# One head's PSUM units shifted by a pair, four small moves between engines, and one reordered copy in a four-layer graph kernel

## The chip, the cores and the metric

The kernel runs on one Trainium2 chip with 8 cores. Each core computes one graph of the batch of 8 on its own, and the cores exchange nothing. A time is the device time of the slowest core in microseconds. A core has five engines that run their own instruction streams side by side: TensorE (PE, matrix products into PSUM), VectorE (DVE), ScalarE (ACT), GpSimd (POOL) and SyncE (SP, which here issues every DMA). They are ordered only by semaphores.

## What is computed

Per graph there are 1024 nodes with 128 features in `x` and a weighted adjacency `adj` of 1024 x 1024, where zero means no edge. Each of four graph layers adds to `x` what it makes of the normalised `x`:

```python
h = maximum(layernorm(x), 0);  x = x + GIN(h, adj)          # (1+eps)h + adj@h, then a two-layer MLP
h = maximum(layernorm(x), 0);  x = x + GCN(h, adj)          # D^-1/2 (adj+I) D^-1/2 h W^T, relu
h = maximum(layernorm(x), 0);  x = x + attention(h, adj)    # 8 heads, score + W_e*adj, masked softmax
h = maximum(layernorm(x), 0);  x = x + GAT(h, adj)          # 4 heads
# GAT: coefs = a*softmax(leaky(f1[i]+f2[j]) masked by adj) + (1-a)*softmax(adj); mean of elu(coefs@fts + b + h)
```

The GCN layer needs the sum of every adjacency row (its degree). The attention layer needs, ahead of the softmax, the maximum of every row of masked scores, for each head. The GAT layer needs `softmax(adj)` times `h`, called `caT` below, and a factor `rho` per node and head, that reaches all partitions by a DMA through DRAM.

## The kernel before, in words

The 1024 nodes are T = 8 tiles of 128. `adjN` holds the adjacency by rows, `adjT` by columns, 8 tiles each, both in SBUF for the whole run. PSUM is used as four units U[0] to U[3] of 128 x 1024 f32. The table `uses` gives each product its unit and its turn; PE waits on `free[unit]` ahead of a turn (`wait_free`), and the reader gives the unit back (`freed`). The order of the instructions on each engine is written out by hand, one block of code for each engine. An engine stops at a semaphore wait, and what stands behind it in its block waits too.

These stages meet the change, in order of time (microseconds of the profiled span):

- **Degrees and second layer norm (25 to 41).** The sums of the adjacency rows go to `asum`: rows 0, 1, 2 and 7 by `sum_row` on DVE (L1198), rows 3 to 6 by `row_sum` on ACT (L546, `ACT_ROWS`). `degrees(g)` (L1207) forms degrees, POOL takes the power -1/2 (`degree_power`, L453), DVE goes on with `inverse_degrees` (L1216) and `coefficients(1, g, with_degree=True)` (L1145); ACT then writes the normalised tiles (`normalise`, L523; tiles 6 and 7 are DVE's, `last_tiles`), and PE sums them over the graph in `aggregate(1)` (L762), tile by tile. DVE then takes the maximum of each adjacency row (`max_row`, L1202). POOL, behind its powers, writes the masks of rows 0 to 3 (`mask`, L458).
- **Third layer norm (52 to 60).** The groups of tiles are (0,4), (4,8). For each, DVE forms `statistics`, POOL the power (`norm`, L448), DVE `coefficients`. DVE writes mask 4 in between (`meanwhile`) and masks 5 and 6 behind it (L1285, L1286).
- **Row maxima (63 to 123).** For each head h PE forms the scores of 8 tiles. Two of a head's tiles (t = 0, 1) are read by DVE itself (`direct_max`, L1315). For the other six PE adds the mask, ACT copies the unit to SBUF (`to_sbuf`), and DVE folds the copies (`fold`, L1301). `MAX_UNITS` (L71) is the unit of each of the 64 tiles in order: 2, 1, then 2, 1, 0, 3 over and over. Two further bf16 parts of q and k are made from units 3 and 0 in between (`take_out`, L870; `k_bits` on DVE, L1288; `q_bits` on ACT, L609). After head 5 the first half of the maxima is turned through unit 2 (`turn_shifts(0)` on PE, `shift_row(0)` on ACT, L570).
- **Scores, softmax and weighted sum (123 to 203)**, then the projection (to 210).
- **Start of the GAT layer (210 to 239).** PE sums `softmax_adj(j)` for j = 0 to 7 (L1033) between `features(t)` (L1042), turns `rhoN` (L1072), and later forms `base(0)` and `base(1)` (L1080), which need `caT`. ACT forms `td`, `dj` and `rhoN` (L687 to L689), copies the turned `rho` to `rho_rows` (L692), and SP sends it to DRAM and back to all partitions (L425, L430). ACT scales what arrives (`scaled_rho`, L696), DVE makes the first tile of weights from it (L1504) and only then empties the PSUM units of `features(6)` and `features(7)` (L1498). `base(1)` lies in the unit that `features(6)` held.
- **Weighted sums of the GAT layer (239 to 299):** `weigh` (L1090), 512 matmul records back to back.

## Time and profile before

| | |
|---|---|
| time, median of 3 runs | 307.55 us (307.31 to 307.65) |
| the profiled execution | 307.45 us |
| its span, slowest core (core 4) | 305.7 us; cores 303.2 to 305.7 us |
| granted TensorE clock, mean by core | 0.995 to 0.998 |
| busy: PE, DVE, ACT, POOL | 282.2 (92%), 254.7 (83%), 225.8 (74%), 128.9 us (42%) |
| chain that ended last | PE 40%, DVE 40%, issue 10%, DMA 5%, ACT 2%, POOL 1% |

The span runs from the first to the last instruction of the slowest core; 1.75 us of the profiled execution's time lie outside it. "Busy" is an average over stages with different limits. The chain of work that ended last tells which engine's work each stage waited for. The timeline gives each instruction with its start, its duration and, in brackets, how long its engine stood idle ahead of it and what ended that.

### The profile page before, as it was taken

What the parts mean: (1) busy time and instruction counts of PE and PEld (TensorE: products, weight loads), DVE (VectorE), ACT (ScalarE), POOL (GpSimd) and SP (SyncE); (2) the same over time, 40 slices, a digit from 0 to 9 for tenths busy, and PEclk for the clock granted to TensorE, in tenths of its full rate; (3) what the DMA queues carried; (4) which work ended last, traced back from release to release, by engine and by line L of the source; (5) the groups of instructions that cost most, each with busy time, mean ns of one, the idle gap of its engine ahead of it and who ended that gap; (6) DMA issues with size and microseconds to landing.
All of it is one profiled execution on the core that took longest, in us unless ns stands there. A gap on an engine that the chain in (4) does not pass through costs nothing.

```text
span 305.7 us, 4410 instructions; the slowest of 8 cores (303.2 to 305.7 us)
## 1 busy us (share of the span) xinstructions
PE 282.2 (92%) x1604; PEld 158.4 (52%) x1604; DVE 254.7 (83%) x427; ACT 225.8 (74%) x277; POOL 128.9 (42%) x75
## 2 busy tenths in 40 slices
PE   7999999889999899788998999999998999999992
PEld 7456548534444346511111111157643879999992
DVE  2727899886999999999999999976344979999975
ACT  1766668667997896588888888977687766979612
POOL 1592499330000000799998889993940000000000
PEclk9999999999999999999999999999999999999998
DMA  6999600015799300000000000000004600000001
GB/s 161 342 302 340 225 0 3 0 25 211 112 131 132 41 3 0 3 3 0 0 2 1 0 0 2 1 0 2 0 2 101 175 0 2 1 2 2 0 2 70
DMA packets 7098, 18.34 MB, mean 60 GB/s; under 512 B 914, under 2 KB 1458, under 8 KB 7074
## 3 DMA queue, kind: packets, MB, share of 16 engines
q1 hardware_dynamic: 7076, 18.06, 24.0%
q8 instruction: 13, 0.21, 0.3%
q14 instruction: 9, 0.07, 0.1%
HBM read 15.70 MB, written 2.13 MB: 58 GB/s over the span
## 4 chain that ended last, share of the span: by engine, by line
PE 40%; DVE 40%; issue 10%; DMA 5%; ACT 2%; POOL 1%; SPq 1%; DVEq 0%; POOLq 0%; ACTq 0%
PE U L1091 18%; DVE ring L1369 10%; DVE ring L1312 7%; DVE U L1320 6%; DVE adjN L1369 5%; PE U L776 4%; PE U L1038 3%; DVE stat L1204 3%; DMA adjT<-adj_cols 3%; PE U L753 2%; PE U L1087 2%; DMA misc<-scratch_rho 2%; POOL stat L451 1%; PE U L913 1%; PE U L1044 1%
## 5 line engine op out<-in xcount | busy, mean ns | idle before, releaser
L1091 PEld LDWEIGHTS U<-stacks,ring 128*128 128x128 f32 x512 | 57.6, 192 | 1.4 <-issue 1.2
L1091 PE MATMUL U<-stacks,ring 128*128 128x129 f32 x512 | 57.7, 275 | 0.0
L470 POOL TENSOR_SCALAR m<-adjT 128x1024 f32<-128x1024 f32 x8 | 29.1, 3635 | 54.4 <-DVE mneg L1330 53.2
L531 ACT ACTIVATE ring<-U 128x1024 bf16<-128x1024 f32 x48 | 45.5, 1027 | 7.5 <-PE U L918 3.6
L1369 DVE SCALAR_TENSOR_TENSOR ring<-pm,col,U 128x1024 f32<-128x1024 f32 x40 | 48.3, 1274 | 0.1
L640 ACT ACTIVATE ring<-ring 128x1024 f32<-128x1024 f32 x40 | 42.3, 1057 | 6.2 <-DVE ring L1369 1.5
L753 PE MATMUL U<-stacks 97*128 97x512 bf16 x120 | 36.3, 384 | 8.3 <-DVE ring L1369 5.2
L913 PE MATMUL U<-adjN,misc 128*128 128x512 bf16 x128 | 35.5, 379 | 2.6 <-DVEq L1293 1.5
L1312 DVE TENSOR_TENSOR ring<-ring 128x1536 bf16<-128x1536 bf16 (+2 forms) x40 | 29.6, 755 | 1.9 <-ACT ring L531 1.3
L776 PE MATMUL U<-adjT,hN 128*128 128x512 f32 x64 | 30.0, 598 | 1.0 <-ACT hN L526 0.7
L753 PEld LDWEIGHTS U<-stacks 97*128 97x128 bf16 x120 | 6.8, 97 | 45.3 <-DVE ring L1369 29.2
L918 PE MATMUL U<-adjN,identB 128*128 128x512 bf16 x96 | 28.6, 379 | 0.0
L1369 DVE SCALAR_TENSOR_TENSOR adjN<-pm,col,U 128x1024 f32<-128x1024 f32 x20 | 24.3, 1273 | 0.0
L931 PE MATMUL U<-ring,va 128*32 128x512 f32 x176 | 23.4, 605 | 0.2 <-ACT ring L645 0.2
L640 ACT ACTIVATE adjN<-adjN 128x1024 f32<-128x1024 f32 x20 | 21.1, 1057 | 2.7 <-DVE adjN L1369 0.3
L913 PEld LDWEIGHTS U<-adjN,misc 128*128 128x128 bf16 x128 | 11.7, 98 | 19.6 <-DVE mx L1320 3.2
L799 PE MATMUL U<-ident 128*128 128x128 f32 x142 | 19.9, 295 | 1.6 <-POOL ident L444 1.6
L1504 DVE SCALAR_TENSOR_TENSOR ring<-stacks,td,adjT 128x1024 f32<-128x1024 f32 x16 | 19.8, 1276 | 1.4 <-ACT stacks L704 1.4
L475 POOL TENSOR_TENSOR pm<-m,adjT 128x1024 f32<-128x1024 f32 x8 | 19.0, 2378 | 3.9 <-DVEq L1359 3.5
L799 PEld LDWEIGHTS U<-ident 128*128 128x128 f32 x142 | 19.1, 211 | 2.2 <-POOL ident L444 1.6
L476 POOL TENSOR_TENSOR pm<-m,adjT 128x1024 f32<-128x1024 f32 x8 | 19.1, 2381 | 0.0
L508 POOL TENSOR_TENSOR adjT<-adjT,caT 128x1024 f32<-128x1024 f32 x8 | 18.7, 2387 | 0.1
(189 smaller groups left out, 458.1 us busy)
## 6 DMA issues: line engine op xcount, KB each, us to landing
adjT<-adj_cols SPq DMA_DIRECT2D x8, 512.0 KB, 10.7
adjN<-adj_rows SPq DMA_DIRECT2D x8, 512.0 KB, 17.8
stacks<-scratch_qk_parts SPq DMA_DIRECT2D x12, 256.0 KB, 13.7
scratch_qk_parts<-misc SPq DMA_DIRECT2D x2, 768.0 KB, 4.8
misc<-scratch_rho SPq DMA_DIRECT2D x3, 512.0 KB, 7.1
late_sb<-late SPq DMA_DIRECT2D x1, 900.0 KB, 19.9
xin<-x_tiles SPq DMA_DIRECT2D x2, 256.0 KB, 5.7
tmpT<-scratch_rho SPq DMA_DIRECT2D x1, 512.0 KB, 10.0
```

Of the source, the lines that this page charges most:

```text
L470: nc.gpsimd.tensor_scalar(m0[:, :], adjT[:, j, :], 0.0, MASKED, ALU.is_equal, ALU.mult).then_inc(m0_ready, 1)
L531: freed(nc.scalar.activation(dst, u[:, :], ACT.Copy), *key)
L640: nc.scalar.activation(score_tile(n), score_tile(n), ACT.Exp).then_inc(weights, 1)
L753: last = pe.matmul(half(u, i), lhsT, half(rhs, i), start=True, stop=True)
L776: last = pe.matmul(half(u, k), hN[:, m, :], half(adjT[:, m, :], k), start=(m == 0), stop=(m == T - 1 and k == 0), skip_group_check=True)
L799: pe.matmul(out, ident[:, :], ident[:, :], start=True, stop=True)
L913: last = pe.matmul(half(u, i), parts[:, 0, 0, t * P:(t + 1) * P], half(kh[h], i), start=True, stop=t < DIRECT)
L918: last = pe.matmul(half(u, i), identB[:, :], half(maskN[t], i), start=False, stop=True)
L931: last = pe.matmul(pv[32 * h4:32 * h4 + 32, k * HALF:(k + 1) * HALF], va[:, j, HG * g + h4, :], half(score_tile(b * HG + h4), k), start=(j ...
L1091: return pe.matmul(acc_of(h, t), ring[:, j, t * P:(t + 1) * P], vals[:, j, h, :], start=(j == 0 and t in (0, 3, 6)), stop=(j == T - 1), sk ...
L1312: ins = V.tensor_tensor(f[:, :, 0:width], f[:, :, 0:width], f[:, :, width:2 * width], ALU.max)
L1369: ins = V.scalar_tensor_tensor(score_tile(n), pm[:, bass.ds(sign[h] + (j % 2) * 2 * N, N)], wabs[:, h:h + 1], u[:, :], ALU.mult, ALU.add)
```

## The change

1. `MAX_UNITS`: the first four of the 64 tiles now take units 2, 1, 2, 1 and the cycle 2, 1, 0, 3 starts two tiles later, so that each later tile has the unit that its second predecessor had.
2. Row 7's sum moves from DVE to the end of ACT's row sums. DVE's `max_row(0)` moves ahead of `degrees(2)`, which now waits for five sums of ACT.
3. The third layer norm has the groups (0,4), (4,6), (6,8); mask 4 on DVE stands behind both groups' statistics and the second group's coefficients; POOL has three powers.
4. Mask 6 moves from DVE to POOL, behind its powers and ahead of the memsets of `adjN`; it waits for masks 4 and 5 and for six of ACT's sums of exponentials. DVE's mask 7 waits for it.
5. In the GAT layer ACT forms `rhoN` ahead of `td` and `dj`, and all six remaining `penalty` operations follow the copy of `rho_rows`. PE turns `rhoN` ahead of `softmax_adj(5)`.
6. ACT copies `caT` (`softmax(adj)` times `h`) ahead of the first `scaled_rho`, not behind it.

```diff
--- before.py
+++ after.py
@@ -37,10 +37,10 @@
     HT = T // 2
 
     LN_ACT = T - 2
-    THIRDS, HALVES = [(0, 2), (2, 4), (4, 8)], [(0, 4), (4, 8)]
-    LN_GROUPS = [THIRDS, THIRDS, HALVES, THIRDS]
-    ACT_ROWS = (3, 4, 5, 6)
-    POOL_MASKS = 4
+    THIRDS = [(0, 2), (2, 4), (4, 8)]
+    LN_GROUPS = [THIRDS, THIRDS, [(0, 4), (4, 6), (6, 8)], THIRDS]
+    ACT_ROWS = (3, 4, 5, 6, 7)
+    POOL_MASKS, LATE_MASK = 4, 6
     WARM = (11, 2, 14, 8, 4, 9, 3)
     assert D == P and NH == 2 and H == 8 and T == 8 and H3 == 4
 
@@ -68,7 +68,7 @@
     use(3, "q", 1)
 
     DIRECT = 2
-    MAX_UNITS = [2, 1] + [[2, 1, 0, 3][n % 4] for n in range(H * T - 2)]
+    MAX_UNITS = [2, 1, 2, 1] + [[2, 1, 0, 3][n % 4] for n in range(H * T - 4)]
 
     def max_order(h):
         return [0, 2, 3, 4, 1, 5, 6, 7] if h else [0, 2, 1, 3, 4, 5, 6, 7]
@@ -345,7 +345,7 @@
             if t < POOL_MASKS:
                 eng.wait_ge(pool_mask, t + 1)
             else:
-                eng.wait_ge(mask_ready, t - POOL_MASKS + 1)
+                eng.wait_ge(*((pool_mask, POOL_MASKS + 1) if t == LATE_MASK else (mask_ready, (4, 5, 7).index(t) + 1)))
 
         def wait_normalised(eng, i, t):
 
@@ -490,8 +490,11 @@
             degree_power(2)
             for t in range(POOL_MASKS):
                 mask(t)
-            for g in range(2):
+            for g in range(3):
                 norm(2, g)
+            pool.wait_ge(mask_ready, 2)
+            pool.wait_ge(adj_sum, LATE_MASK)
+            nc.gpsimd.tensor_scalar(maskN[LATE_MASK], adjN[:, LATE_MASK, :], 0.0, MASKED, ALU.is_equal, ALU.mult).then_inc(pool_mask, 1)
             pool.wait_ge(k_part, 1)
             for h in range(1, H):
                 wait_mask(pool, h)
@@ -589,6 +592,7 @@
             row_sum(5)
             normalise(1, 1, x)
             row_sum(6)
+            row_sum(7)
             normalise(1, 2, x)
             for t in range(5):
                 exp_sum(t)
@@ -683,14 +687,14 @@
             for j in range(EARLY):
                 penalty(j)
             nc.scalar.activation(vals[:, :, :, P], one.unsqueeze(1).to_broadcast([P, T, H3]), ACT.Copy).then_inc(ones_col, 1)
+            wait_read(act, "f12")
+            nc.scalar.activation(rhoN[:, :, :].rearrange("p h t -> p t h"), f1x[:, :, :], ACT.Exp, scale=-(1.0 - LEAK)).then_inc(rho_small, 1)
             wait_read(act, "f2b")
             nc.scalar.activation(td[:, :, :], f2m[:, :, :], ACT.Exp)
             nc.scalar.activation(dj[:, :, :], f2m[:, :, :], ACT.Exp, scale=LEAK).then_inc(decays, 1)
-            nc.scalar.activation(rhoN[:, :, :].rearrange("p h t -> p t h"), f1x[:, :, :], ACT.Exp, scale=-(1.0 - LEAK)).then_inc(rho_small, 1)
-            penalty(EARLY)
             u = wait_full(act, "rho")
             freed(nc.scalar.activation(rho_rows, u[0:H3 * T, 0:P], ACT.Copy), "rho")
-            for j in range(EARLY + 1, T):
+            for j in range(EARLY, T):
                 penalty(j)
 
             def scaled_rho(h, j):
@@ -719,11 +723,10 @@
                         freed(ins, "acc", h)
                 ins.then_inc(scaled, 1)
 
+            act.wait_ge(tile_used, W0)
+            freed(nc.scalar.activation(caT[:, :], U[2][:, :], ACT.Copy), "ca")
             for h in range(H3):
                 for j in range(T):
-                    if (h, j) == (0, 1):
-                        act.wait_ge(tile_used, W0)
-                        freed(nc.scalar.activation(caT[:, :], U[2][:, :], ACT.Copy), "ca")
                     if h >= 2 and j == 3:
                         elu_exp(h - 2)
                     scaled_rho(h, j)
@@ -1066,10 +1069,10 @@
             made("f2t")
             filled(pe.matmul(u[:, 0:H3], f2top.to_broadcast([H3, P]), ident[0:H3, 0:H3], start=True, stop=True), "f2b")
             features(2)
-            softmax_adj(5)
             u = wait_free("rho")
             pe.wait_ge(rho_clipped, 1)
             filled(pe.transpose(u[0:H3 * T, 0:P], rhoN[:, :, :].rearrange("p h t -> p (h t)"), ident[:, :]), "rho")
+            softmax_adj(5)
             features(3)
             for j in range(6, T):
                 softmax_adj(j)
@@ -1162,9 +1165,11 @@
                 ready(1)
                 coefficients(i, 0)
                 statistics(i, 1, src)
+                statistics(i, 2, src)
+                coefficients(i, 1)
                 if meanwhile:
                     meanwhile()
-                coefficients(i, 1)
+                coefficients(i, 2)
                 last_tiles(i, src)
 
             def half_nodes(u):
@@ -1208,7 +1213,7 @@
 
                 c = slice(*THIRDS[g])
                 if g:
-                    dve.wait_ge(plain_sum, (0, 1, 4)[g])
+                    dve.wait_ge(plain_sum, (0, 1, 5)[g])
                 own(V.tensor_scalar(deg[:, c], asum[:, c], 1.0, None, ALU.add))
                 V.tensor_scalar(degc[:, c], deg[:, c], 1e-30, None, ALU.max).then_inc(deg_ok, 1)
                 own(V.tensor_scalar(deg[:, c], deg[:, c], 0.0, None, ALU.is_gt))
@@ -1249,9 +1254,8 @@
             inverse_degrees(1)
             coefficients(1, 1, with_degree=True)
             statistics(1, 2, x)
-            sum_row(7)
+            max_row(0)
             degrees(2)
-            max_row(0)
             inverse_degrees(2)
             coefficients(1, 2, with_degree=True)
             last_tiles(1, x)
@@ -1264,6 +1268,8 @@
                 dve.wait_ge(adj_sum, t)
                 if t == POOL_MASKS:
                     dve.wait_ge(pool_mask, t)
+                elif t == LATE_MASK + 1:
+                    dve.wait_ge(pool_mask, POOL_MASKS + 1)
                 else:
                     dve.wait_ge(mask_ready, t - POOL_MASKS)
                 V.tensor_scalar(maskN[t], adjN[:, t, :], 0.0, MASKED, ALU.is_equal, ALU.mult).then_inc(mask_ready, 1)
@@ -1283,7 +1289,6 @@
             dve.wait_ge(k_half, 1)
             own(V.tensor_copy(parts[:, 1, 0, 0:HALF], U[uses[("k", 0)][0]][:, 0:HALF]))
             mask(5)
-            mask(6)
 
             def k_bits(k):
                 u = wait_full(dve, "k", k)
```

## Rows read from the trace of the kernel before

**Rows 1.** Busy time by engine: columns PE, PEld, DVE, ACT, POOL, in us.
```profile
239.40:298.90 59.50, 59.50 (x513) 57.59 (x512) 52.86 (x60) 39.88 (x56) 0.00 (x0) 1.00 0.05 15
```

**Rows 2.** Timeline of DVE, second layer norm; columns: start, us, instruction, idle before.
```profile
37.10 0.17 DVE L1213 TENSOR_SCALAR stat<-stat 128x4 f32<-128x4 f32 x1
...
38.70 0.79 DVE L1219 TENSOR_TENSOR stat<-stat 128x4 f32<-128x4 f32 x1
...
39.73 0.16 DVE L1150 SCALAR_TENSOR_TENSOR stat<-mv,stat 128x4 f32<-128x4 f32 x1
```

**Rows 3.** Timelines of ACT, POOL and PE over the same stretch.
```profile
35.11 1.04 ACT L548 ACTIVATE ring<-adjN 128x1024 f32<-128x1024 f32 x1
36.05 0.19 ACT L548 ACTIVATION_READ_ACCUMULATOR ring<-adjN 128x1 f32 x1
...
38.44 3.64 POOL L463 TENSOR_SCALAR mask<-adjN 128x1024 bf16<-128x1024 f32 x1
...
40.53 1.98 PE L776 MATMUL U<-adjT,hN 128*128 128x512 f32 x4 [0.51 <-ACT hN L526]
```

**Rows 4.** Timeline of all engines: an early mask on POOL, DVE beside it.
```profile
14.85 3.65 POOL L470 TENSOR_SCALAR m<-adjT 128x1024 f32<-128x1024 f32 x1
15.03 0.90 DVE L1191 TENSOR_SCALAR col<-col 128x8 f32<-128x8 f32 x1
```

**Rows 5.** Timelines of DVE and POOL: two-tile statistics, third layer norm.
```profile
28.82 0.49 DVE L1137 BATCH_NORM_STATS2 st<-x 128x6 f32<-128x128 f32 x2
...
57.13 0.69 DVE L1269 TENSOR_SCALAR adjN<-adjN 128x1024 bf16<-128x1024 f32 x1
58.73 0.16 DVE L1150 SCALAR_TENSOR_TENSOR stat<-mv,stat 128x4 f32<-128x4 f32 x1 [0.90 <-POOL stat L451]
...
29.98 0.70 POOL L451 TENSOR_TENSOR stat<-stat,col 128x2 f32<-128x2 f32 x1 [2.65 <-DVE stat L1143]
...
53.85 1.04 POOL L451 TENSOR_TENSOR stat<-stat,col 128x4 f32<-128x4 f32 x1 [0.33 <-DVE stat L1143]
57.30 1.39 POOL L451 TENSOR_TENSOR stat<-stat,col 128x4 f32<-128x4 f32 x1 [2.42 <-DVE stat L1143]
```

**Rows 6.** Timelines of DVE and PE, row maxima of head 0.
```profile
67.79 0.14 DVE L1320 DVE_READ_ACCUMULATOR2_ANT mx<- 128x1 f32 x1
...
69.12 0.60 PE L913 MATMUL U<-adjN,misc 128*128 128x512 bf16 x2 [1.50 <-DVEq L1293]
```

**Rows 7.** Timelines of ACT, PE and DVE at the end of head 5.
```profile
105.56 0.26 ACT L572 ACTIVATE mrow<-U 32x128 bf16<-32x128 f32 x1
...
105.07 1.02 PE L913 MATMUL U<-adjN,misc 128*128 128x512 bf16 x4
...
106.46 1.22 DVE L1320 CUSTOM_DVE_ANT_0 U<-U,mask 128x1024 f32<-128x1024 f32 x1
```

**Rows 8.** Chain that ended last, start of the GAT layer; columns: start, us, what.
```profile
224.70 1.72 PE U L1038 x4
...
228.24 5.10 DMA misc<-scratch_rho
...
233.42 1.15 ACT stacks L704
234.57 0.92 ACT caT L726
...
235.74 3.67 PE U L1087 x8
239.41 5.36 PE U L1091 x48
```

**Rows 9.** Timelines of ACT, PE and DVE over the same stretch.
```profile
224.58 0.24 ACT L689 ACTIVATE rhoN<-f1x 128x32 f32<-128x32 f32 x1
...
231.52 2.93 PE L1044 MATMUL U<-late_sb,hT 128*128 128x512 f32 x6
...
235.87 1.28 DVE L1437 TENSOR_TENSOR stacks<-U,small_sb 128x512 f32<-128x512 f32 x2
```

## The prediction

> **What bounds the kernel now.** I read the chain that ended last first, then the timelines of the five places the diff touches. The chain is one line of waits from the first instruction to the last, so an edit counts only where it shortens this line, or lengthens another past it. It runs on VectorE (DVE) through the row maxima and the scores, and on TensorE (PE) from 239.4 to 298.9: there PE is busy for all of 59.50 us at full clock [rows 1], and the whole last stage simply starts when it can. So any microsecond won ahead of 239.41 is won at the end, if the stages between hand it on. DVE is busy without a gap worth naming in most of 41 to 195, and hands on shifts one to one. All sums below are made against the profiled execution (307.45 us, span 305.7); the median of the runs is 307.55, 0.10 above it, and I apply the change in time to the median.
>
> **Row 7's sum on ScalarE (part 2).** It takes a 1.2 us reduction off DVE, but `max_row(0)` only moves into its place, and DVE then waits. ACT's sum of row 6 is one activation and one accumulator read, 35.11 to 36.24 [rows 3], 1.13 us; row 7's follows at 36.28 and ends at 37.41. Behind it on ACT stands the normalisation of tiles 4 and 5, which waits for later coefficients anyway, so ACT itself pays nothing. DVE sees the fifth sum at 37.5. The first two steps of `degrees(2)` end at 37.9 where the second ended at 37.27 before [rows 2]: 0.62 later. POOL's power, and the mask that POOL starts right behind it, move by the same: mask 0 from 38.44 [rows 3] to 39.06. `inverse_degrees(2)` can start at 39.09; before it started at 38.70, held up behind `max_row(0)`.
>
> Now the price that decides. `inverse_degrees` is a tensor-tensor on 128x4 elements. Such an instruction should take 0.16 us, but here it took 0.79 and ended at 39.49 [rows 2], 1.05 us after POOL's mask began at 38.44 [rows 3]. The same shows early in the run: a 128x8 operation of DVE, started 0.18 us behind POOL's mask operation at 14.85, took 0.90 and ended 1.08 us after that start [rows 4]. So a mask on POOL shuts out such DVE operations for about its first 1.05 us, and not for the rest of its 3.64. In the changed kernel `inverse_degrees` (39.09) and the mask (39.06) start together. If the small one slips in first, the next product (`rstd` by `dinv`, also a tensor-tensor) meets the closed door and ends at 39.06 + 1.05 = 40.11; the last coefficient (0.20 behind it, 0.16 long) ends at 40.3. Before it ended at 39.89 [rows 2]. That is +0.43. If the first one is shut out too, it is +0.6; if neither is, the coefficient ends at 39.64, -0.25. PE's tile 4 already waited 0.51 us for it [rows 3], so all of it goes to PE, to the last tiles, and to the seven row maxima that run on DVE without a break up to 50.3. I take **+0.43**, bounds -0.25 to +0.6. POOL's four masks now end 0.6 later, at 54.1, and the first power of the next norm, at 53.85 before [rows 5], would come at 54.28: just enough room, no cost.
>
> By the Trainium skill, page "SBUF — State Buffer", section "Who interferes with whom", a VectorE instruction with two SBUF inputs and a GpSimd instruction share a port pair that the first one holds for its whole instruction. The trace agrees that one is shut out, but measures 1.05 us of 3.64. What the whole-instruction rule would give is the last rival below.
>
> **Third layer norm in three groups, mask 4 behind the statistics (part 3).** Statistics of two tiles take from 28.82 to the start of POOL's power at 29.98, 1.16 us, and the power of two tiles 0.70, against 1.04 for four [rows 5]. From 55.63 on: group (4,6) has its power at 57.5, group (6,8) asks for its power at 57.78. Tiles 4 and 5 so get coefficients 1.1 us earlier than before (58.73 [rows 5]); ACT's copy of the turned first half stands ahead of them, which leaves 0.4 to 0.5. But mask 4 now runs on DVE from 57.70 to 58.39, on top of POOL's second power. Before, it lay from 57.13 to 57.82 on the power that started at 57.30, and that took 1.39 in place of 1.04 [rows 5]: 0.35 lost, as if POOL needed the port from 57.47 on. The same arithmetic (57.95 to 58.39) gives 0.70 + 0.44, a power that ends at 58.92, and coefficients at 58.96, 0.23 behind the 58.73 of before. Tiles 6 and 7 end 0.23 later, but PE has tiles 4 and 5 behind it by then and needs two transposes, not three. I take **+0.1**, bounds -0.25 to +0.25.
>
> **Mask 6 on POOL (part 4).** It takes 0.7 us off DVE at 61.2. DVE there was ready for the second half of k at 62.25, within 0.05 of PE, so without the mask DVE is early and the gain is nothing; it covers the 0.23 above. POOL starts it when mask 5 is done and ends some 3.6 us later, at about 65.3. Behind it on POOL stand the memsets of the key rows, which began at 63.7, and behind these SP's seven small DMAs for heads 1 to 7: all 1.7 us later. PE needs the first one only for head 1, at 71.3, and mask 6 itself at about 70. Cost **0**; if this cover were gone, up to 1.
>
> **Head 0's units (part 1).** Ahead of the fifth tile PE waited 1.50 us, up to 69.12, for unit 0 and the third part of k that DVE copied out of it [rows 6]. With the new table this tile takes unit 2. That was given back by DVE's second direct maximum, whose accumulator read ends at 67.93 [rows 6]; PE starts at 68.0. Its sixth tile takes unit 1, free since 67.8, its seventh unit 0, free at 69.1 when PE wants it at 69.7. ACT's copies, the first fold and head 1's first maximum follow 1.12 us earlier; mask 7 on DVE ends at 70.0, just ahead of the fold at 70.1. From there the heads are paced by DVE, and it keeps the lead: **-1.1**, bounds -0.6 to -1.2.
>
> **The price after head 5.** The first half of the maxima is still turned through unit 2, but that unit is now the one of head 6's first tile, not its third. PE has to wait until ACT has copied `mrow`, which ends at 105.82, behind three unit copies; before, it went on at 105.07 in another unit [rows 7]. So it starts at 105.9; two products take 0.60 [rows 6] and the hop to DVE about 0.2: DVE starts at 106.7, not 106.46 [rows 7]. PE then is 0.8 behind where it was, and 0.56 to 1.0 ahead of DVE at the next direct maxima, so it is paid once: **+0.25**, bounds 0 to +0.6. At the end of head 7 the units are also others, but DVE's folds last to 123.6 either way.
>
> **Start of the GAT layer (parts 5 and 6).** Before: `rhoN` (224.58 [rows 9]) behind `td` and `dj`; then PE's `softmax_adj(5)`, 1.72 us from 224.70, ahead of turning it; then the round through DRAM, whose broadcast took 5.10 from 228.24 and let ACT start at 233.42; then ACT's `caT` copy behind `scaled_rho` [rows 8]. `rhoN` now comes 0.4 earlier, and PE turns it at 224.8 in place of 226.4: the DRAM round lands at 231.9, 1.5 earlier. PE idles 0.25 for it, and `softmax_adj(5)` to (7) end 0.23 later, at 231.9. Then a new chain is last: ACT's `caT` copy from 232.0, `scaled_rho` 0.92 behind it [rows 8] at 232.93 (before 233.42), DVE's first tile from 234.2 to 235.4, then DVE empties `features(6)`, half of the 1.28 of the pair [rows 9], by 236.1. PE ends its features at 234.45 + 0.1 [rows 9], does `base(0)` (half of 3.67 [rows 8], some 1.75) and has to wait for nothing: `base(1)` from 236.25, and the weighted sums from 238.0 where they started at 239.24 to 239.41: **-1.2**, bounds -0.5 to -1.7. The whole 1.5 of the DMA is not won, nor the 3.67 of the base products, since half of these still wait for DVE. The six penalties that now stand behind the `rho_rows` copy on ACT end at 231.2, ahead of all this.
>
> **Sum:** +0.43 + 0.1 + 0 - 1.1 + 0.25 - 1.2 = -1.5. Span 305.7 to 304.2, time 307.55 to **306.0 us**.
>
> **The rivals.** (a) The door is open: the small DVE operations slip past POOL's mask and its second power, parts 2 and 3 give -0.25 and -0.2 in place of +0.53, and the time is 305.0. For it: the two starts lie 0.03 apart. Against: two such instructions stand in a row. (b) The GAT start gains only 0.5, because ACT or DVE hold `caT` or `features(6)`: 306.7. (c) Head 0's gain is eaten by another wait, the late key rows behind POOL's mask 6 or the unit of `mrow`: 307.1. (d) Both (b) and (c), so that the edits only move waits: 307.5, no change. (e) On the other side: POOL's mask 0 holds the port for its whole 3.64 us. Then the product `rstd` by `dinv` ends at 39.06 + 3.64 + 0.2 = 42.9 and the coefficient at 43.1, 3.2 later than before in place of 0.43: 306.0 + 2.8 = **308.8**. It decides from a hold of about 2.6 us on. The 0.79 and 0.90 of [rows 2, 4] speak against it. This is what the Trainium skill's rule on "SBUF — State Buffer" would make of this change.
>
> **How the numbers follow.** Chances: forecast 0.42, (a) 0.20, (b) 0.14, (c) 0.10, (d) 0.05, (e) 0.05, others 0.04. Forecast, (a), (b) and part of (c) lie more than 0.2% (0.6 us, about what a measurement of this kernel tells from no change) below 307.55: 0.80. Within 0.2%: most of (c), and (d), 0.13. Slower: (e) and half of the others, 0.07. The range 304.6 to 307.2 holds the forecast, (a), (b) and (c) with the bounds of their terms.
>
> **What would show it.** The coefficient of tiles 4 to 7 at 40.3 (39.6 in (a), 43.1 in (e)); a 128x4 or the product behind it near 0.8 us; the second two-tile power near 1.1 us; PE's wait in head 0 gone down to 0.4, and head 1's first maximum 1.1 nearer to the start of head 0; a wait for ACT of about 0.8 ahead of head 6; the base products split, with the weighted sums starting some 1.5 us earlier than 239.4 in all plus or minus what the first parts give. The forecast is wrong if the weighted sums no longer run back to back, or if the broadcast, alone on the queue as before, takes other than 5.1 us.

## The result, and the profile after

The changed kernel takes 307.31 us, median of 21 runs, against 307.61 us for 21 runs of the kernel before on the same chip. The ratio is 0.9982, with a 95% interval of 0.9974 to 0.9990: 0.55 us faster, and 0.18% is inside what the prediction called no change. The forecast was 306.0 us, range 304.6 to 307.2, so 307.31 lies outside the range. Three of these 21 executions and one of the 21 of the kernel before were disturbed and took 324 to 340 us; here and in the experiments the medians hold such executions, while the ratios, the counts and every number "without a drop" leave them out (here the medians would be 307.03 and 307.58, the 0.55 us of the ratio).

The profiled execution took 307.56 us, with a span of 305.8 us on the slowest core. From its page, the busy times, the granted TensorE clock in 40 slices, and the chain by engine:

```profile
PE 283.4 (93%) x1599; PEld 160.3 (52%) x1604; DVE 254.0 (83%) x427; ACT 226.8 (74%) x279; POOL 133.0 (43%) x77
...
PEclk9999999999999999799999999999999999999998
...
PE 46%; DVE 38%; issue 8%; ACT 4%; POOL 2%; DVEq 0%; POOLq 0%; ACTq 0%
```

DMA has gone from the chain (5% before) and PE has grown from 40% to 46%. The clock row has one 7, in the slice from 122 to 130 us (the 8 at the end comes behind PE's last products, and every core has it). From the view of the cores (span and mean granted clock):

```profile
core 1: 304.5 us, clock 0.994
...
core 4: 305.8 us, clock 0.991
...
core 6: 304.6 us, clock 0.996
core 7: 303.1 us, clock 0.997
```

Before, core 4 had 305.7 and core 6 303.2; the median was 305.1. After, six cores stand between 304.4 and 304.6, and six of the eight have become faster. Core 6, the fastest before, has become slower, and core 4, at the lowest clock, stands where it stood. So the profile says two things at once: most cores gained, and the one that sets the time lost its gain. To see where, I cut each core's timeline at the same marks. All times are differences between two instruction starts on core 4, and the last column is the mean over the cores.

| stage, from mark to mark | core 4 before | core 4 after | change | predicted | change on the mean core |
|---|---|---|---|---|---|
| statistics of the 2nd norm to the first step after lin1 | 16.13 | 16.70 | +0.57 | +0.43 | +0.57 |
| to the second half of k | 11.98 | 12.14 | +0.16 | +0.1 | +0.16 |
| head 0's first direct maximum to head 1's | 9.43 | 8.29 | -1.14 | -1.1 | -1.14 |
| to head 6's first direct maximum | 33.09 | 33.38 | +0.29 | +0.25 | +0.29 |
| to the first score | 17.13 | 17.16 | +0.03 | 0 | +0.03 |
| first to last score | 71.83 | 73.02 | +1.19 | 0 | -0.19 without core 4 |
| last score to the products for f1, f2 | 22.21 | 22.21 | 0 | 0 | 0 |
| to the start of the weighted sums | 21.61 | 20.66 | -0.95 | -1.2 | -0.31 |
| weighted sums to the end | 60.77 | 60.77 | 0 | 0 | 0 |
| sum | | | +0.15 | -1.5 | -0.6 |

Core 4 also started 0.07 later and spent 0.01 more between two marks of the table, which gives the 0.23 by which its last product ended later (300.24 against 300.01). All terms of the forecast but the last came out to within 0.15. Two things broke the sum: a stage that nobody touched, and the last term, which is a third as large on the mean core.

**The norms.** VectorE and GpSimd around the second norm's last group, core 4 (columns as before: start, duration, engine, line, operation, tiles, and in brackets the idle time and its releaser):

```profile
37.53 0.17 DVE L1217 TENSOR_SCALAR stat<-stat 128x4 f32<-128x4 f32 x1 [0.40 <-ACT ring L551]
...
39.10 1.03 DVE L1224 TENSOR_TENSOR stat<-stat 128x4 f32<-128x4 f32 x1 [1.12 <-POOL stat L456]
40.17 0.16 DVE L1152 TENSOR_TENSOR stat<-stat 128x4 f32<-128x4 f32 x1
40.36 0.16 DVE L1153 SCALAR_TENSOR_TENSOR stat<-mv,stat 128x4 f32<-128x4 f32 x1
```

```profile
39.08 3.64 POOL L463 TENSOR_SCALAR mask<-adjN 128x1024 bf16<-128x1024 f32 x1
...
57.43 0.70 POOL L451 TENSOR_TENSOR stat<-stat,col 128x2 f32<-128x2 f32 x1 [1.90 <-DVE stat L1146]
58.42 1.14 POOL L451 TENSOR_TENSOR stat<-stat,col 128x2 f32<-128x2 f32 x1 [0.29 <-DVE stat L1146]
```

The fifth row sum released DVE at 37.53 and POOL's mask began at 39.08, as forecast (37.5 and 39.06). The 128x4 product at 39.10 took 1.03 us and ended at 40.13, 1.05 behind the start of the mask; of the two bounds this is the one for "the first is shut out too". It stands for the 0.79 of [rows 2]. The second two-tile power took 1.14 in place of 0.70: mask 4, on DVE at that time, cost it 0.44, the figure worked out from the 1.39 of [rows 5].

**Head 0 and the turn after head 5.** PE in head 0 and ahead of head 6, and DVE's first maximum of head 6:

```profile
68.79 0.61 PE L916 MATMUL U<-adjN,misc 128*128 128x512 bf16 x2 [0.36 <-DVE mx L1325]
```

```profile
105.64 1.02 PE L916 MATMUL U<-adjN,misc 128*128 128x512 bf16 x4 [1.27 <-ACT mrow L575]
```

```profile
106.42 1.23 DVE L1325 CUSTOM_DVE_ANT_0 U<-U,mask 128x1024 f32<-128x1024 f32 x1 [0.21 <-PE U L916]
```

PE's wait of 1.50 [rows 6] is down to 0.36, and head 1 begins 1.14 nearer to head 0. The new wait of 1.27 for ACT's `mrow` stands where the prediction put it, with the size of +0.29 on DVE.

**The scores.** PE on core 4 around the second turn of the maxima, and beside it what the granted clock and the engines did from 126 to 130 us on cores 1 and 4 (window, its length, busy time and count of PE, PEld, DVE, ACT, POOL; then the granted clock, the DMA share, GB/s):

```profile
123.66 0.27 PE L896 MATMUL U<-ident,mneg 128*32 128x128 f32 x1 [0.56 <-issue]
124.92 0.60 PE L756 MATMUL U<-stacks 97*128 97x512 bf16 x2 [0.99 <-DVE ring L1374]
125.36 0.83 PE L802 MATMUL U<-ident 128*128 128x128 f32 x6
126.11 0.92 PE L756 MATMUL U<-stacks 97*128 97x512 bf16 x2
126.83 1.48 PE L802 MATMUL U<-ident 128*128 128x128 f32 x6
128.11 1.06 PE L756 MATMUL U<-stacks 97*128 97x512 bf16 x2
128.96 1.18 PE L802 MATMUL U<-ident 128*128 128x128 f32 x6
129.97 0.60 PE L756 MATMUL U<-stacks 97*128 97x512 bf16 x2
```

```profile
126.00:130.00 4.00, 3.92 (x26) 2.86 (x26) 4.00 (x4) 3.60 (x4) 3.92 (x3) 1.00 0.01 4
...
126.00:130.00 4.00, 4.00 (x19) 3.17 (x19) 3.08 (x4) 3.17 (x3) 3.92 (x3) 0.57 0.01 2
```

```profile
123.58 4.86 DVE L1374 SCALAR_TENSOR_TENSOR ring<-pm,col,U 128x1024 f32<-128x1024 f32 x4
129.37 3.81 DVE L1374 SCALAR_TENSOR_TENSOR ring<-pm,col,U 128x1024 f32<-128x1024 f32 x3 [0.92 <-PE U L756]
133.34 1.28 DVE L1374 SCALAR_TENSOR_TENSOR ring<-pm,col,U 128x1024 f32<-128x1024 f32 x1 [0.16 <-PE U L756]
```

Six products of L802 took 0.83 us at 125.36 and 1.48 at 126.83; two score products took 0.60 at 124.92 and 1.06 at 128.11. The granted clock of the stretch is 0.57 on core 4, between the two levels (1 is 2.4 GHz, 0.5 is 1.2 GHz), and 1.00 on core 1: core 4 ran at the lower one for about 3.4 us (0.43 of 4.00 us lost at half the clock). DVE, which sets the pace of the scores and ran from 123.6 without a gap, waited 0.92 us at 129.37 and 0.16 at 133.34, and its lead never comes back. Ahead of the drop PE stood idle for 0.56 and 0.99 us around the turned maxima. It stood so on all eight cores, also on those whose clock stayed up, and before the change, here core 4 of that kernel:

```profile
123.66 0.27 PE L893 MATMUL U<-ident,mneg 128*32 128x128 f32 x1 [0.57 <-issue]
124.92 0.60 PE L753 MATMUL U<-stacks 97*128 97x512 bf16 x2 [0.99 <-DVE ring L1369]
```

**The GAT start.** PE, ACT and the queue of SP on core 4:

```profile
226.17 0.27 PE L1074 MATMUL U<-ident,rhoN 128*32 128x128 f32 x1 [0.30 <-DVE rhoN L1460]
...
236.04 3.60 PE L1090 MATMUL U<-m,caT 128*128 128x512 f32 x8
239.47 5.52 PE L1094 MATMUL U<-stacks,ring 128*128 128x129 f32 x48
```

```profile
226.48 0.27 ACT L696 ACTIVATE mrow<-U 32x128 f32<-32x128 f32 x1 [0.63 <-PE U L1074]
...
233.47 1.02 ACT L727 ACTIVATE caT<-U 128x1024 f32<-128x1024 f32 x1 [1.04 <-PE U L1041]
234.39 2.18 ACT L708 ACTIVATE stacks<-misc,dj 128x1024 f32<-128x1024 f32 x2
```

```profile
228.16 4.98 SPq L430 DMA_DIRECT2D misc<-scratch_rho  x3
```

The copy to `rho_rows` comes 7.67 behind the first f1/f2 product, 8.94 before; the forecast wanted 1.5, the trace gives 1.27. The first `scaled_rho` comes 0.92 behind the `caT` copy, as forecast, and waits for the broadcast no more. The base products take 3.60 in one piece, without the 1.28 of idle time that stood ahead of them before:

```profile
235.74 3.67 PE L1087 MATMUL U<-m,caT 128*128 128x512 f32 x8 [1.28 <-ACT caT L726]
```

The forecast had them split in two by a wait for `features(6)`; they aren't. From the turn of `rhoN` at 226.17 to the weighted sums PE has no idle time any more.

### The profile page after: what moved, and what is told of

The parts are those of the page before. It is cut to its first block, busy times and chain, and to the rows that moved or that the text cites. A ratio compares the mean times of both kernels' runs of the same rounds, so it can differ in the third digit from the quotient of the medians.

```text
span 305.8 us, 4410 instructions; the slowest of 8 cores (303.1 to 305.8 us)
## 1 busy us (share of the span) xinstructions
PE 283.4 (93%) x1599; PEld 160.3 (52%) x1604; DVE 254.0 (83%) x427; ACT 226.8 (74%) x279; POOL 133.0 (43%) x77
## 4 chain that ended last, share of the span: by engine, by line
PE 46%; DVE 38%; issue 8%; ACT 4%; POOL 2%; DVEq 0%; POOLq 0%; ACTq 0%
PE U L1094 18%; DVE ring L1374 8%; DVE ring L1317 7%; DVE U L1325 6%; DVE adjN L1374 5%; PE U L779 5%; PE U L802 4%; PE U L1041 4%; PE U L756 3%; DVE stat L1209 3%; PE U L1090 2%; PE U L1047 1%; PE U L916 1%; ACT ring L663 1%; POOL stat L451 1%
## 5 line engine op out<-in xcount | busy, mean ns | idle before, releaser
L802 PE MATMUL U<-ident 128*128 128x128 f32 x142 | 21.4, 309 | 1.6 <-POOL ident L444 1.6
L802 PEld LDWEIGHTS U<-ident 128*128 128x128 f32 x142 | 20.8, 226 | 2.6 <-POOL ident L444 1.6
L451 POOL TENSOR_TENSOR stat<-stat,col 128x2 f32<-128x2 f32 (+1 forms) x12 | 10.2, 853 | 22.1 <-DVE stat L1146 22.1
```

Of the source, the lines that this page charges most:

```text
L802: pe.matmul(out, ident[:, :], ident[:, :], start=True, stop=True)
```

## The experiments

All ratios are against the kernel before on the same chip. A "drop" is a core in one execution whose mean granted clock is 0.9925 or less; in the profiled executions every such core shows one stretch at the lower level ahead of the last 10 us, and no other core does; it lies in the place shown above except on two cores of run 11, where it lies at 58 to 62 us. In the executions that weren't profiled the place isn't known.

**1. The kernel before against itself.** No edit.

> The kernel before once more, for the clock of each core in every execution. Theory 1 (the change brings the clock drop between 126 and 130 us): 307.6 us, ratio 1.000, no core below a mean clock of 0.993 in any undisturbed execution, against 13 of 144 core records of the changed kernel. Theory 2 (that drop belongs to the stage and to every kernel of this family): the same 307.6, but about 1 core record in 11 at a mean clock of 0.991 or lower.

308.41 us against 308.33, ratio 0.9989 (0.9962 to 1.0016). Drops: 2 of 64. Its cores took 20.25 to 21.67 from the f1/f2 products to the weighted sums, the same spread as in the profile of before.

**2. The GAT start alone (parts 5 and 6).**

```diff
+            wait_read(act, "f12")
+            nc.scalar.activation(rhoN[:, :, :].rearrange("p h t -> p t h"), f1x[:, :, :], ACT.Exp, scale=-(1.0 - LEAK)).then_inc(rho_small, 1)
             wait_read(act, "f2b")
...
-            penalty(EARLY)
...
+            act.wait_ge(tile_used, W0)
+            freed(nc.scalar.activation(caT[:, :], U[2][:, :], ACT.Copy), "ca")
             for h in range(H3):
...
             features(2)
-            softmax_adj(5)
             u = wait_free("rho")
...
+            softmax_adj(5)
             features(3)
```

> The kernel before with parts 5 and 6 alone (rhoN first, turned ahead of softmax_adj(5); caT copied ahead of the first scaled_rho). The weighted sums should start 20.64 us after the f1/f2 products on every core, against 20.1 to 21.7 before, which gives the slowest core -1.0: 306.6 us, ratio 0.9968. Nothing ahead of 224 us changes, so theory 1 expects no clock drop near 126; if the tail gain were hidden elsewhere, the ratio would be 1.000.

307.76 us, ratio 0.9984 (0.9970 to 0.9998). The weighted sums start 20.64 behind the f1/f2 products on every core. Drops: 6 of 96. The profiled execution has one, on core 5, in the same place:

```profile
126.00:130.00 4.00, 4.00 (x20) 3.17 (x19) 3.14 (x3) 3.60 (x4) 3.92 (x2) 0.62 0.01 2
```

Nothing ahead of 224 us differs from the kernel before, so the edit can't have brought it. Executions without any drop (7 of 12) have a median of 307.48 against 307.91 for the kernel before (15 of 25): -0.43 us, between the 0.31 that the mean core has to gain and the 0.97 of core 4 of [rows 8] (21.61 to 20.64). The stage came out as expected, the time did not: 1.0 was expected from the slowest core.

**3. Head 0's units alone (part 1).**

```diff
-    MAX_UNITS = [2, 1] + [[2, 1, 0, 3][n % 4] for n in range(H * T - 2)]
+    MAX_UNITS = [2, 1, 2, 1] + [[2, 1, 0, 3][n % 4] for n in range(H * T - 4)]
```

> The kernel before with part 1 alone (PSUM units one pair later). From head 0's first maximum to head 1's: 8.3 us, not 9.43; the wait for the copy of mrow ahead of head 6 gives back 0.29. The scores so start 0.83 earlier in every core. Theory 1 with the units as the cause of the clock drop: executions without it at 306.8 us, those with it at about 307.9, and about 1 core record in 11 with it. Theory 1 with another cause: all at 306.8, ratio 0.9973.

307.64 us, ratio 0.9978 (0.9950 to 1.0005). The two stages are 8.29 and 33.38, the other stages stand as in the kernel before. Drops: 10 of 80. Without drops 306.81 (only 3 of 10 executions) against 307.91, which is -1.10; the mean core without a drop took 304.36 against 305.04, -0.68. The stage marks ask for -0.85, between the two.

**4. Row 7's sum alone (part 2).**

```diff
-    ACT_ROWS = (3, 4, 5, 6)
+    ACT_ROWS = (3, 4, 5, 6, 7)
...
-                    dve.wait_ge(plain_sum, (0, 1, 4)[g])
+                    dve.wait_ge(plain_sum, (0, 1, 5)[g])
...
-            sum_row(7)
-            degrees(2)
             max_row(0)
+            degrees(2)
```

> The kernel before with part 2 alone (row 7 summed on ScalarE). inverse_degrees meets POOL's mask 0 and takes about 1.03 us, the coefficients of tiles 4 to 7 come 0.55 later, and everything behind is later by that: 308.15 us, ratio 1.0018. If the port were not the cause, the coefficients would come 0.25 earlier and the time would be 307.3. A clock drop near 126 in some cores would put the cause of it on a shift in time and not on the units.

308.89 us, ratio 1.0005 (0.9983 to 1.0027), where 1.0018 was expected. Drops: 5 of 64. The stage takes 16.69, the 128x4 product 1.03:

```profile
39.01 1.03 DVE L1220 TENSOR_TENSOR stat<-stat 128x4 f32<-128x4 f32 x1 [1.12 <-POOL stat L456]
```

Without drops 308.44 (only 3 of 8 executions) against 307.91, +0.53; the mean core +0.44. The ratio alone can't tell this from nothing; the stage, 16.13 before, can. So part 2 only costs. Between the first and the last score this kernel took 71.66 instead of 71.84, though nothing there was changed.

**5. The changed kernel again,** on another chip. No edit.

> The changed kernel once more, on the chip and beside the runs of before that give both a clock record. So far 15 of 264 undisturbed core records of the kernel before have a mean clock of 0.9925 or less, and 13 of 144 of the changed one. Theory 1 (the drop belongs to the stage, the change does not bring it): both kernels show it in 5 to 10 of 100 core records, and executions without it stand 0.9 to 1.1 us apart: ratio near 0.997. Theory 2 (the change makes it likelier): twice as many in the changed kernel on the same chip, and a ratio near 0.998 or above.

307.01 us, ratio 0.9969 (0.9942 to 0.9996). Drops: 5 of 88; without them 306.97. The kernel before beside it: 17 of 240, without them 307.93. So without drops the change is worth 0.96 us.

**6. The changed kernel with PE kept busy around the second turn.** `keep_clock` issues small products whose result nobody reads.

```diff
                         wait_free("maxT", 1)
-                        keep_clock(WARM[5])
+                        keep_clock(11)
                         turn_shifts(1)
+                        keep_clock(4, U[3][:, HALF:HALF + P])
```

> The changed kernel with TensorE kept at work around the second turn of the maxima: 11 products, not 9, ahead of it and 4 behind it, which fill 0.4 of the 0.56 us and 0.9 of the 0.99 us that it idles there. If these idles bring the drop of the granted clock between 125 and 130 us, no core record is at 0.9925 or less and the time is that of the executions without it: about 1.0 us less than the changed kernel in half of the executions, median 0.5 less. If they do not, 5 to 10 of 100 core records show the drop and the time is the changed kernel's.

307.01 us, ratio 0.9961 (0.9942 to 0.9981), and no drop in 96. The median is that of run 5, which had few drops on this chip, and not the 0.5 less that was expected; what went is the drops.

**7. Parts 1, 5 and 6, with the first turn in unit 0.** The turn after head 5 no longer lies in the unit of head 6's first tile.

```diff
+    MAX_UNITS = [2, 1, 2, 1] + [[2, 1, 0, 3][n % 4] for n in range(H * T - 4)]
...
         if h == 5:
-            use(2, "maxT", 0)
+            use(0, "maxT", 0)
... and the edits of run 2
```

> The kernel before with parts 1, 5 and 6 alone, and the first turn of the maxima through unit 0, not 2. Parts 2 to 4 together cost 0.72 in the trace (0.56 for the row sum, 0.16 for the norm), and the wait for the copy of mrow 0.29 of which I expect all back. So 1.0 us less than the changed kernel, about 2.0 less than before: 305.6 where before has 307.6, ratio 0.9935. If the norm's part was worth something in the changed kernel after all, only 0.6 to 0.8 less than it.

307.40 us, ratio 0.9972 (0.9956 to 0.9987). The turn's price is gone: 33.08 to head 6, with head 0 at 8.29. And yet the kernel takes 307.40 where 305.6 was expected, and is slower than run 5: 41 of 88 core records have a drop, at least one in each of the 11 executions; the cores without one took 303.96 on average, against 305.10 for such cores of the kernel before. PE on core 1, one of the cores without a drop, around the second turn:

```profile
123.31 0.27 PE L892 MATMUL U<-ident,mneg 128*32 128x128 f32 x1 [0.97 <-issue]
124.57 0.61 PE L752 MATMUL U<-stacks 97*128 97x512 bf16 x2 [0.99 <-DVE ring L1368]
```

The idle time ahead of the turned maxima had grown from 0.56 to 0.97 us, on all eight cores. Five of the eight cores of this profile have the drop.

**8. The same with PE kept busy** (the edit of run 6 on the kernel of run 7).

> The same with TensorE kept at work as in after_warm. If the idles bring the clock drop, no core record is at 0.9925 or less and the median is that of the executions of mix without the drop, some 0.4 to 0.6 less than the median of mix: ratio about 0.992. If not, the same as mix.

306.20 us, ratio 0.9929 (0.9902 to 0.9956), no drop in 64. PE at the same place:

```profile
122.60 0.27 PE L892 MATMUL U<-ident,mneg 128*32 128x128 f32 x1 [0.53 <-issue]
122.71 1.05 PE L798 MATMUL U<-ident 128*128 128x128 f32 x8
123.86 0.60 PE L752 MATMUL U<-stacks 97*128 97x512 bf16 x2
```

The one gap is 0.53, the other is filled. Runs 7 and 8 differ in this edit alone: 1.2 us on the median, and 41 of 88 against 0 of 64.

**9. The kernel before with PE kept busy** (the edit of run 6 on the kernel before).

> The kernel before with nothing changed but TensorE kept at work around the second turn of the maxima (11 products ahead of it, 4 behind it). If the idles are what brings the clock drop, no core record is at 0.9925 or less, where the kernel before has 32 of 504, and the median falls by 0.2 to 0.4 us, since about 4 in 10 executions of before have a core with the drop: 307.9 against 308.1, ratio 0.999. All of the changed kernel's remaining gain, 0.9 to 1.0, then stays its own. If the ratio were 0.996, the clock and not the edits would be what separates the kernels.

307.83 us, ratio 1.0005 (0.9987 to 1.0022). Drops: 3 of 96, where none was expected; the kernel before beside it had 12 of 136. The edit by itself brings nothing here: without drops the medians are 307.75 and 307.74. The executions with the three drops weren't profiled, so where these lie isn't known. They cost their cores 2.7 to 3.0 us (307.7 to 308.0 against a mean of 305.0), where the drops at the second turn in the profiled executions cost 1.0 to 1.5, so they may be of another kind.

**10. Run 8 with parts 3 and 4, and mask 4 moved behind the last tiles.** The second power then meets no mask on DVE.

```diff
                 statistics(i, 1, src)
-                if meanwhile:
-                    meanwhile()
+                statistics(i, 2, src)
                 coefficients(i, 1)
+                coefficients(i, 2)
                 last_tiles(i, src)
+                if meanwhile:
+                    meanwhile()
... with the third group of part 3 and mask 6 on GpSimd as in part 4
```

> mix_warm (parts 1, 5, 6, first turn through unit 0, TensorE kept at work) with parts 3 and 4 added, but with mask 4 on VectorE behind last_tiles, so that it does not hold the port against POOL's second power. That power should take 0.70, not 1.14, and from the first lin1 step to the second half of k it should be 11.7 to 11.9 us, against 11.98 before and 12.14 in the changed kernel: 0.1 to 0.3 less than mix_warm, 305.9 to 306.1 where before has 308.1. If the mask on the port was not the cause, it is 12.1 again and 0.1 to 0.2 more than mix_warm.

305.37 us (305.32 to 305.99), ratio 0.9922 (0.9908 to 0.9937), no drop in 48. GpSimd on core 4, and two of its cores:

```profile
56.77 0.70 POOL L451 TENSOR_TENSOR stat<-stat,col 128x2 f32<-128x2 f32 x1 [1.90 <-DVE stat L1146]
57.75 0.70 POOL L451 TENSOR_TENSOR stat<-stat,col 128x2 f32<-128x2 f32 x1 [0.29 <-DVE stat L1146]
```

```profile
core 1: 303.5 us, clock 0.996
...
core 5: 302.6 us, clock 0.994
```

Both powers take 0.70. The stage up to k is 11.70: 0.28 less than before, 0.44 less than in the changed kernel. With 302.6 to 303.5 the cores lie within 0.9 us. This version is 2.5 us faster than the kernel before beside it. The changed kernel wasn't run against it on one chip; its own ratios are 0.9982 and, in run 5, 0.9969.

**11. The changed kernel with POOL's first mask held back** until the coefficients of the second norm's last group are made. One execution.

```diff
             degree_power(2)
+            pool.wait_ge(ln_coef, group_number(1, 2))
             for t in range(POOL_MASKS):
```

> The changed kernel with POOL's mask 0 held back until the last coefficient of the second norm is there. If the mask shuts the small operation out, inverse_degrees takes 0.16 and not 1.03, and the first lin1 step comes 0.87 earlier: 15.8 after the last statistics, not 16.69. POOL's four masks then end at about 55.0, the first power of the third norm waits for them some 1.4, and the second half of k is later than in the changed kernel: 29.4 after the last statistics, not 28.83, 0.6 lost in all. If something other than the port holds inverse_degrees, it stays near 1.0 us long.

307.58 us, with drops on three cores. DVE and POOL on core 1:

```profile
39.27 0.16 DVE L1225 TENSOR_TENSOR stat<-stat 128x4 f32<-128x4 f32 x1 [1.12 <-POOL stat L456]
...
39.86 1.43 DVE L1159 TENSOR_SCALAR hN<-x,stat 128x128 f32<-128x128 f32 x2
```

```profile
39.91 3.64 POOL L463 TENSOR_SCALAR mask<-adjN 128x1024 bf16<-128x1024 f32 x1 [0.75 <-DVE stat L1154]
```

The product takes 0.16, not 1.03: it was the mask. But the mask now begins at 39.91 on top of the pair of 128x128 operations, and these take 1.43 in place of 0.60. The stage is 16.64 on the other cores (16.76 on this one), 0.05 better than 16.69, where 15.8 was expected. Up to the second half of k it is 28.8 in both kernels, where a loss of 0.6 was expected. The miss is mine: I had priced the instruction that is freed and not the next one that needs the same access.

**12. The third norm's groups alone (part 3, mask 6 left on DVE).** One execution.

```diff
-    LN_GROUPS = [THIRDS, THIRDS, HALVES, THIRDS]
+    LN_GROUPS = [THIRDS, THIRDS, [(0, 4), (4, 6), (6, 8)], THIRDS]
...
                 statistics(i, 1, src)
+                statistics(i, 2, src)
+                coefficients(i, 1)
                 if meanwhile:
                     meanwhile()
-                coefficients(i, 1)
+                coefficients(i, 2)
```

> The kernel before with part 3 alone (three groups, mask 4 behind both statistics; masks 5 and 6 stay on VectorE). POOL's second power takes 1.14 under mask 4, last_tiles ends 0.2 later, and with mask 6 still on VectorE the second half of k starts 12.2 to 12.3 after the first lin1 step, against 11.98 before and 12.14 in the changed kernel. Read from the marks of each core; the one time says nothing at this size. If it is 12.14 too, mask 6 on POOL bought nothing even here.

307.90 us. GpSimd on core 2:

```profile
57.69 1.14 POOL L451 TENSOR_TENSOR stat<-stat,col 128x2 f32<-128x2 f32 x1 [0.29 <-DVE stat L1143]
```

1.14 again, and the stage takes 12.14, exactly as in the changed kernel and less than the 12.2 to 12.3 expected. So mask 6 on GpSimd neither covered nor cost anything there: its price is the 0 that was forecast, but not for the reason given, since it was to cover 0.23 and covered nothing. Drops on cores 1 and 4.

## Why the prediction missed

**Row sum, +0.43: mis-sized, +0.57.** The step "if the small one slips in first" was the wrong branch. It started 0.02 behind the mask and was shut out until 1.05 behind the mask's start; then the next product took its 0.16. The 1.05 is the figure read from [rows 2, 4], and the bound +0.6 was right.

**Norm in three groups, +0.1: mis-sized, +0.16.** The 0.44 that the second power would lose was right. Run 10 shows that the order of mask 4, not the third group, costs: with the mask last, the three groups (and mask 6 on GpSimd) win 0.28.

**Mask 6, 0.** As said at run 12, the sum was right and its cover wasn't there.

**Head 0, -1.1 and the turn, +0.25: -1.14 and +0.29.** Runs 3 and 7 show each by itself.

**The GAT start, -1.2: this step failed.** It failed in two places. The first is the chain that was to be last, over ACT's `caT` copy, `scaled_rho`, DVE and `base(1)`. What is last is PE by itself, which has no idle time from the turn of `rhoN` on. The forecast let PE's features end 0.1 later than before; counted from the first f1/f2 product they end at 17.39 on core 4, and 16.82 before, 0.57 later. PE idles 0.30 ahead of the turn, because DVE's clip of `rhoN` took 0.38, and the rest of the 0.57 comes with the broken run of products around it. The base products then took 0.2 less than reckoned, which leaves the 0.25 by which the term missed on core 4. That `rho_rows` came 1.27 earlier and not 1.5 cost nothing.

The second place is "the broadcast took 5.10", read from the slowest core and used for the kernel. The fastest core of before, core 6, in its queue and its PE rows, and core 4 in the same view of its queue:

```profile
227.35 4.37 SPq L430 DMA_DIRECT2D misc<-scratch_rho  x3
```

```profile
233.40 3.60 PE L1087 MATMUL U<-m,caT 128*128 128x512 f32 x8
```

```profile
228.24 5.93 SPq L430 DMA_DIRECT2D misc<-scratch_rho  x3
```

On core 6 PE had no wait ahead of the base products. Over the eight cores the stage before was 20.09 to 21.69 long, and on each of them it was 15.7 longer than the time of the broadcast in its queue (4.37 to 5.99), so the broadcast is what spread it. After, it is 20.62 to 20.67. The change took a DMA with a wide spread off the path and left PE's own work, 20.09 with no wait on core 6 of before and 0.58 longer now. Core 4 won 0.95, core 5 1.06, core 6 lost 0.58, and the mean core won 0.31. For the kernel, over the executions of run 2 without a drop, it was 0.43 where 1.2 was forecast.

In the two profiles side by side this fault stays hidden, since it was a slow core that won. From the ends of the weighted sums: the slowest end before is 300.01, after it is 298.97 if core 4 is left out, 1.04 earlier. The executions without any drop say about the same: 306.62 (8 of 18), against 307.61 for all those of the kernel before, which have no record by core on this chip; run 5 has 0.96 with drops left out on both sides. So without drops the change is worth 1.0 us. The way from 1.5 to 1.0 in the profiles: core 4's stages give 0.15 - 1.38 = -1.23, because the sum of norms was 0.20 dearer and the GAT start 0.25 poorer, while the scores gave 0.19 that nobody had forecast; it started 0.08 later; and core 5 is now last, 0.11 behind.

**"PE is busy ... at full clock": the step that was missing.** This was read from 239.4 to 298.9 [rows 1] and then taken for the whole line. Of the 18 executions of the changed kernel 10 have a drop, their median is 307.61, and in 9 of the 10 the slowest core is one with a drop. A drop at the second turn costs its core 1.0 to 1.5 us in the profiled executions (here the 1.38 between 71.64 and 73.02). The median of these 18 is 307.03, between 306.62 and 307.61; the 307.31 is that of all 21. The drops aren't brought by the change: over all runs before has 44 of 640 core records (6.9%), the changed kernel 18 of 232 (7.8%). What the change did is to even out the cores. Before, they were 2.5 us apart, and a drop on a fast core could be hidden. In the changed kernel seven cores end within 0.5 us (core 4 taken without its drop), and a drop on any of them is paid nearly in full. That a drop hurts the changed kernel more for this reason is argued and only in part shown: executions with a drop have a median 0.99 and 0.98 us above those without in the changed kernel (this chip and that of run 5), and 0.43, 0.56 and 0.90 on three chips before.

That PE's idle time around the second turn brings drops is shown by runs 7 and 8, which differ in nothing else: 41 of 88 to 0 of 64. The edit shortens the first gap and fills the second in one, so which of the two matters isn't known. The pair of runs 5 and 6 (5 of 88 to 0 of 96) and the one on the kernel before (12 of 136 to 3 of 96) point the same way, each too small to say it alone; and the drops in run 11 at 58 to 62 us, like the dearer ones of run 9, show that this seam isn't the only place. Why the same idle time of 0.56 and 0.99 lets one core in fourteen fall and not the others wasn't found.

**The rivals.** (a), the open door, is out: 1.03 and 1.14. (e), POOL's mask holding the port for its whole 3.64 us, is out: 1.05 of 3.64. This is the rule of the Trainium skill, page "SBUF — State Buffer", section "Who interferes with whom", that the first holds the shared pair for its whole instruction. Run 11 agrees with it that the mask shuts DVE out (0.16 in place of 1.03 without it); for how long, the traces here measure 1.05 us. (b) says a GAT gain of 0.5; in run 2 it was 0.43, though for another reason than ACT or DVE holding something. (c) and (d) are out: head 0's gain went through. None of them was a core falling behind by itself, and the range had no place for it.

**What stays open.** Without a drop, the scores take 71.64 in the changed kernel in place of 71.84, also with part 2 alone (71.66) and part 3 alone (71.70), and not with parts 1, 5 or 6. PE's product for the fifth score starts 6.03 behind the second turn and not 6.23. It may be the row of shifts, which a DMA brings there, but that wasn't tried.

## What to carry to other kernels

On a kernel whose time is that of the slowest of several cores, read every term on all of them: a term from the slowest core's DMA is a gain of that core, and the time goes down only to the next one. Then look for what hits one core at random (here a clock drop of 3.4 us in one core record in fourteen), since a kernel with even cores paid for it here in half of its executions; idle time of PE at the seam of two stages is a place to look, and a few products without a reader there were worth 1.2 us in run 8 and nothing in run 9. And where a small VectorE operation is held up by a GpSimd operation, moving the latter only helps if nothing behind it needs the same access.

## What was unexpected

- The mask of 128x1024 on GpSimd, 3.64 us long, shuts small DVE operations out for 1.05 us from its start: a 128x4 product that started 0.02 behind it took 1.03, and a pair of 128x128 operations that had begun 0.05 before it took 1.43 in place of 0.60. Behind that DVE ran at its usual durations while the mask went on (0.16 at 40.36). The other way round, a GpSimd power of 0.70 took 1.14 when DVE's mask 4, 0.69 long, ran beside it (58.31 to 59.00 on core 4).
- The granted clock of a single core fell to the lower level for 3.4 us, seldom with 0.56 and 0.99 us of idle time ahead (7 to 8% in the two kernels), often with 0.97 and 0.99 (47%), never in 208 core records with the second gap filled in the kernels of runs 6, 8 and 10, and 3 times in 96 in run 9.
- The broadcast through DRAM, the same bytes on each core at nearly the same time, took 4.37 us on one core and 5.99 on another in the queue's view, and the stage was spread by the same amount.
